# Two convolutions on 1024 x 1024 images: 36 steps of y kept on the chip, and a quarter of layer 0's low halves on GpSimd

## The chip, the cores and the metric

The kernel runs on one core of one Trainium2 chip. The metric is the device time of one execution in microseconds; three runs of the kernel before took 3039.94, 3040.13 and 3044.93 us, median 3040.13 us.

## What is computed

Eight images of 8 channels and 1024 x 1024 pixels, float32, pass through two layers, each a group norm, a 3x3 convolution of the normed image with padding, a bias, and the sum with the layer's input:

```python
def _gn(v, G=4, eps=1e-5):
    g = v.reshape(B_, G, C_ // G, H_, W_)
    m = jnp.mean(g, axis=(2, 3, 4), keepdims=True)
    s = jnp.var(g, axis=(2, 3, 4), keepdims=True)
    return ((g - m) / jnp.sqrt(s + eps)).reshape(v.shape)

x = x + _L0_conv_ref(_gn(x), L0_conv_weight, L0_conv_bias)
x = x + _L1_conv_ref(_gn(x), L1_conv_weight, L1_conv_bias)
```

So layer 0 of an image needs the moments of the whole x, and layer 1 those of the whole y, the output of layer 0.

## The kernel before

**Tasks.** Each image is cut into T = 64 steps; a step is one task of a layer: 128 partitions x 1024 pixels of result, 0.524 MB. It reads two neighbouring groups of its input, one of which the task before has read already. PE forms it with 48 matmuls of 64x512 (two groups, three products, two column offsets, four tiles of the array). The three products are the high half of the weights with the high half of the input, low with high, and high with low (L523, in the function convolve): inputs and weights are split into a float16 high half and a float16 remainder, the low half.

**Who does what for a task.** SP loads an x group (or, for layer 1, a y group) into one of INS = 4 buffers `ins`, or the group is already in `y_cache`. GpSimd adds pads to the rim columns of an x group (L827; L832 for the first and last rows). ScalarE makes the high half (split_high, L428), DVE the low half (split_low, L773, source times factor minus high half) into one of SPLITS = 6 slots of `split`. PE convolves (L534) into one of two PSUM buffers. ScalarE evacuates (L461) into one of OUTS = 4 buffers `outs`, or into `y_cache`. DVE takes the moments of y (L785), GpSimd stores (L857). For layer 1 GpSimd also writes the side column of the split (L842, semaphore `sided`, for which PE waits at L527) and copies the rim (L846). An `ins` buffer is free for the next load when its low half is done (L366).

**Chunks.** The moments of the next image's x are found from 64 chunks of that image (`x_rows`), loaded into free slots of `y_cache` or into `ins` and read by DVE (gather, L608). A chunk is as large as a group.

**Order.** Layer 0 of image 0 runs alone (64 tasks). Then image b's layer 0 and image b-1's layer 1 alternate: layer 1 runs backwards from step 63, so that the last steps of y are used first. After HEAD = 10 tasks of layer 0 come 54 pairs, pair p being step 63 - p of layer 1 and step p + 10 of layer 0, then ten tasks of layer 1. At last layer 1 of image 7 runs alone. There are 1024 tasks; splits are made LOOK = 3 tasks ahead.

**The cache.** The last CACHED = 32 steps of an image's y stay in `y_cache`; the first SEAM = T - CACHED = 32 are stored to `y` and loaded again. Pairs 0 to 21 therefore store y, pairs 31 to 53 load it. The list `room` (L102) sets how many chunks of the next image go to each of the first 50 pairs; with SEAM = 32 its condition never holds and the chunks are spread evenly. `chunk_places` (L161) says which slots of the cache are free for chunks.

**GpSimd's order.** For task n it does: store(n), take_rim(n + 2) (side column and rim), pad(n + 4).

Of the kernel before, what the change touches and what calls it, by code (L numbers as in the profile page):

```python
# [9 lines left out]
ALU = mybir.AluOpType  # L10
# [19 lines left out]
CHUNKS = 64  # L30
CACHED = 32
OWN_C, OWN_M, OWN_AM, OWN_W, OWN_R, OWN = 0, 1, 2, 3, 4, 5
# [9 lines left out]
def schedule(B, T, seam):  # L42
# [34 lines left out]
    for t in range(T - 14):  # L77
        for _ in range(2 if t < CHUNKS - T + 14 else 1):
            put(chunks, t, (1, index))
            index += 1  # L80
# [8 lines left out]
    for b in range(1, B):  # L89
# [11 lines left out]
        index = 0  # L101
        room = [0.2 if T - 1 - p <= seam and p + HEAD < seam else 1.2 for p in range(T - HEAD - 4)]  # L102
        for p in range(len(room)):
# [17 lines left out]
def conv_preact_program(nc, x, x_rows, band, delta, bias, ones, mask, own_mask, pad_mask, out, out_edge):  # L121
# [39 lines left out]
    def chunk_places(image, n):  # L161
        if image == 1:
            return CACHED - RING
        pair = (n - number[Task(1, image - 2, T - 1)]) // 2
        for first, end, i in ((5, 18, 0), (18, 33, 12), (33, 49, CACHED - RING)):

            assert i + RING + 1 <= first and end <= SEAM + i - HEAD
            if first <= pair < end:
                return i
        return None  # L170
# [27 lines left out]
    for n in sorted(chain_at):  # L198
        for item in chain_at[n]:
            if item[:2] == ("F", 1):  # L200
                finished.update(dict.fromkeys(item[2], max(finished.values()) + 1))


# [8 lines left out]
    with ExitStack() as ctx:  # L212
# [69 lines left out]
        high_done = [sem(f"high_done{l}") for l in range(2)]  # L282
        low_done = [sem(f"low_done{l}") for l in range(2)]
        sided = sem("sided")
        rim_taken = sem("rim_taken")
# [29 lines left out]
        def chunk_place(image, index):  # L315
# [8 lines left out]
            return loaded_into(k), loaded[load_at[k] % INS], 16 * transfers(k)  # L324

        def source(layer, image, g):
            if cached(layer, g):
# [9 lines left out]
        def _(sp):  # L337
# [19 lines left out]
            def load(k):  # L357

                i = load_at[k]
                if i >= INS:  # L360
# [3 lines left out]
                    else:  # L364
                        l = "xy".index(before.kind)
                        sp.wait_ge(low_done[l], place(l, before.image, before.index) + 1)  # L366
                to, signal = loaded_into(k), loaded[i % INS]
# [32 lines left out]
        def _(act):  # L400
# [6 lines left out]
            def split_high(k):  # L407
                l, b = k.layer, k.image
                for g in new_groups(k):
# [13 lines left out]
                    if i >= SPLITS:  # L423
                        before = halves[i - SPLITS]
                        act.wait_ge(conv_done, done_with(before[0], place(*before)) + 1)
                        if before[0] == 1:
                            act.wait_ge(rim_taken, place(*before) + 1)
                    nc.scalar.activation(half_of(l, b, g, 0), source(l, b, g), ACT.Identity,  # L428
                                         scale=factor[:, l, b % 2:b % 2 + 1]).then_inc(high_done[l], 1)

            def evacuate(n, k):
# [55 lines left out]
        def _(pe):  # L487
# [24 lines left out]
            def convolve(n, k):  # L512
# [8 lines left out]
                for i, (g, dg) in enumerate(order):  # L521
                    slot = half_at[l, b, g] % SPLITS
                    for part, (weights, half) in enumerate(((w_high, 0), (w_low, 0), (w_high, 1))):  # L523
# [4 lines left out]
                        if g in new and part == 2:  # L528
                            pe.wait_ge(low_done[l], place(l, b, g) + 1)
                        for dn in range(2):  # L530
# [42 lines left out]
        def _(dve):  # L573
# [195 lines left out]
            def split_low(k):  # L769
                l, b = k.layer, k.image  # L770
                for g in new_groups(k):
                    dve.wait_ge(high_done[l], place(l, b, g) + 1)
                    nc.vector.scalar_tensor_tensor(  # L773
# [37 lines left out]
        def _(pool):  # L811
# [22 lines left out]

            def take_rim(k):

                if k.step == T - 1:
                    pool.wait_ge(params_ready[1], k.image + 1)
                for g in new_groups(k):
                    at, slot = place(1, k.image, g), half_at[1, k.image, g] % SPLITS  # L840
                    pool.wait_ge(high_done[1], at + 1)
                    nc.gpsimd.tensor_copy(split[:, slot, :, :, 0], pad_split[:, k.image % 2, :, :]).then_inc(sided, 1)  # L842
                    pool.wait_ge(low_done[1], at + 1)
# [22 lines left out]
            for n, k in enumerate(tasks):  # L866
                store(n, k)
                if n + 2 < len(tasks) and tasks[n + 2].layer == 1:
                    take_rim(tasks[n + 2])
                if n + LOOK + 1 < len(tasks) and tasks[n + LOOK + 1].layer == 0:  # L870
                    pad(tasks[n + LOOK + 1])

            for s in range(OUTS):
# [111 lines left out]
```

## Time and profile before

| | |
|---|---|
| median of three runs | 3040.13 us |
| the profiled execution | 3044.61 us |
| its span in the trace | 3042.8 us |
| mean granted TensorE clock | 0.988 |
| PE, DVE, ACT, POOL busy | 91%, 88%, 76%, 28% |
| HBM traffic | 680.70 MB read, 407.37 MB written |

In the profile the engines are PE (TensorE's matmuls), PEld (its weight loads), DVE (VectorE), ACT (ScalarE), POOL (GpSimd) and SP (SyncE, which here only issues loads). L461 is line 461 of the kernel. Matmuls are pipelined, so a busy PE is not a PE at its peak. The chain of work that ended last gives 34% of the span to DMA, 33% to PE and 23% to DVE.

### The profile page before, as it was taken

How to read it: one execution, taken by the hardware profiler on the slowest of the kernel's cores; microseconds unless marked ns; L12 is line 12 of the kernel's file. 1: busy time of each engine (PE TensorE's matmuls, PEld its weight loads, DVE VectorE, ACT ScalarE, POOL GpSimd, SP SyncE). 2: the span in 40 equal slices, each digit the busy share in tenths (PEclk: the TensorE clock that was granted, in tenths of full speed). 3: DMA queues.
4: the chain of work that ended last, by engine and by line, in shares of the span. 5: the costliest groups of instructions: out<-in, count | busy, mean ns of one | idle time of the engine just before them, and what ended most of it. 6: DMA issues, size and time to landing. Idle time of an engine off the chain costs nothing.

```text
span 3042.8 us, 112915 instructions
## 1 busy us (share of the span) xinstructions
PE 2767.5 (91%) x50080; PEld 1719.7 (57%) x50080; DVE 2671.8 (88%) x3640; ACT 2308.7 (76%) x2098; POOL 866.6 (28%) x2364
## 2 busy tenths in 40 slices
PE   0577899999999999999999999999999999999998
PEld 0233565656565575545655565555655557779766
DVE  8999999998999889988999989999899988777653
ACT  0356677887787877877888778878788778888787
POOL 0111223224332333223332233322332233332332
PEclk9999999999999999999999999999999999999999
DMA  9899699999999999999999999999999999879768
GB/s 392 336 414 350 208 347 413 366 389 349 399 403 384 365 351 416 381 390 340 381 416 373 398 336 394 412 369 373 356 411 392 384 355 326 307 252 307 273 257 335
DMA packets 301401, 1095.43 MB, mean 360 GB/s; under 512 B 34160, under 2 KB 34416, under 8 KB 300912
## 3 DMA queue, kind: packets, MB, share of 16 engines
q1 hardware_dynamic: 187904, 680.09, 60.8%
q0 software_dynamic: 112000, 407.42, 33.1%
q8 instruction: 393, 6.44, 0.8%
q10 hardware_dynamic: 1008, 0.69, 0.1%
q14 instruction: 96, 0.79, 0.1%
HBM read 680.70 MB, written 407.37 MB: 358 GB/s over the span
## 4 chain that ended last, share of the span: by engine, by line
DMA 34%; PE 33%; DVE 23%; ACT 5%; POOL 2%; issue 2%; SPq 0%; ACTq 0%; DVEq 0%; POOLq 0%
PE conv L534 32%; DMA ins<-x 31%; DVE split L773 10%; DVE x_moments L608 6%; DVE y_moments L785 4%; ACT split L428 4%; POOL ins L827 2%; DMA y<-outs 1%; DMA ins<-y 1%; ACT outs L461 1%; DMA y_cache<-x_rows 1%; DVE mv_y L629 1%; DVE mv_x L623 0%; SPq L354 0%; PE stat L506 0%
## 5 line engine op out<-in xcount | busy, mean ns | idle before, releaser
L534 PE MATMUL conv<-split,w_high 64*64 64x512 f16 x32768 | 2244.5, 380 | 139.3 <-POOL split L842 76.7
L534 PEld LDWEIGHTS conv<-split,w_high 64*64 64x64 f16 x32768 | 1120.5, 107 | 840.9 <-issue 124.3
L534 PE MATMUL conv<-split,w_low 64*64 64x512 f16 x16384 | 1300.4, 378 | 0.0
L428 ACT ACTIVATE split<-ins,factor 128x1026 f16<-128x1026 f32 (+1 forms) x784 | 896.1, 1144 | 474.1 <-POOL ins L827 400.9
L773 DVE SCALAR_TENSOR_TENSOR split<-ins,factor,split 128x1026 f16<-128x1026 f32 (+1 forms) x784 | 1001.1, 1279 | 264.0 <-ACT split L428 250.9
L461 ACT ACTIVATE outs<-conv,shift,undo 128x1024 f32<-128x1024 f32 x760 | 910.7, 1198 | 165.5 <-PE conv L534 142.8
L534 PEld LDWEIGHTS conv<-split,w_low 64*64 64x64 f16 x16384 | 577.7, 107 | 327.3 <-issue 7.0
L608 DVE BATCH_NORM_STATS2 x_moments<-y_cache 128x6 f32<-128x512 f32 x940 | 595.2, 680 | 8.1 <-DMA y_cache<-x_rows 7.8
L827 POOL TENSOR_TENSOR ins<-ins,pads 128x4 f32<-128x4 f32 x520 | 210.0, 404 | 1135.7 <-DMA ins<-x 1058.5
L857 POOL DMA_DIRECT2D out<-outs x512 | 289.3, 565 | 600.6 <-ACT outs L461 583.1
L773 DVE SCALAR_TENSOR_TENSOR split<-y_cache,factor,split 128x1024 f16<-128x1024 f32 x256 | 324.7, 1271 | 41.0 <-ACT split L428 41.0
L461 ACT ACTIVATE y_cache<-conv,shift,undo 128x1024 f32<-128x1024 f32 x256 | 306.2, 1196 | 59.2 <-PE conv L534 59.1
L785 DVE BATCH_NORM_STATS2 y_moments<-outs 128x6 f32<-128x512 f32 x512 | 328.0, 683 | 16.1 <-ACT outs L461 14.6
L785 DVE BATCH_NORM_STATS2 y_moments<-y_cache 128x6 f32<-128x512 f32 x512 | 327.5, 681 | 12.1 <-ACT y_cache L461 11.5
L428 ACT ACTIVATE split<-y_cache,factor 128x1024 f16<-128x1024 f32 x256 | 290.4, 1138 | 7.2 <-DVE undo L705 7.2
L857 POOL DMA_DIRECT2D y<-outs x256 | 140.2, 548 | 359.1 <-ACT outs L461 358.5
L842 POOL COPY split<-pad_split 128x4 f16<-128x4 f16 x520 | 124.5, 239 | 0.2
L846 POOL COPY rim<-split 128x4 f16<-128x4 f16 x520 | 120.4, 232 | 4.7 <-DVE split L773 2.8
L493 PE MATMUL stat<-mv_x,ones_sb 128*128 128x4 f32 x16 | 3.3, 274 | 93.9 <-DVE mv_x L623 93.9
L493 PEld LDWEIGHTS stat<-mv_x,ones_sb 128*128 128x128 f32 x16 | 2.6, 203 | 96.8 <-issue 95.2
L608 DVE BATCH_NORM_STATS2 x_moments<-ins 128x6 f32<-128x512 f32 x84 | 53.7, 681 | 0.0
L506 PE MATMUL stat<-own,band_sb 64*64 64x1 f32 x384 | 20.6, 204 | 28.4 <-DVE own L694 28.4
(70 smaller groups left out, 312.1 us busy)
## 6 DMA issues: line engine op xcount, KB each, us to landing
ins<-x SPq DMA_DIRECT2D x520, 513.0 KB, 7.5
out<-outs POOLq DMA_DIRECT2D x512, 512.0 KB, 7.2
y_cache<-x_rows SPq DMA_DIRECT2D x470, 512.0 KB, 9.4
y<-outs POOLq DMA_DIRECT2D x256, 512.0 KB, 7.9
ins<-y SPq DMA_DIRECT2D x256, 512.0 KB, 6.6
ins<-x_rows SPq DMA_DIRECT2D x42, 512.0 KB, 6.9
y_end<-y_cache POOLq DMA_DIRECT2D x8, 512.0 KB, 6.8
ins<-y_end SPq DMA_DIRECT2D x8, 256.0 KB, 5.4
```

The costliest lines, as they stand in the source:

```text
L428: nc.scalar.activation(half_of(l, b, g, 0), source(l, b, g), ACT.Identity, scale=factor[:, l, b % 2:b % 2 + 1]).then_inc(high_done[l], 1)
L461: nc.scalar.activation(to, conv[:, n % 2, :, :], ACT.Identity, scale=scale, bias=shift[:, l, b % 2, 0:1]).then_inc(evac_done, 1)
L506: last = pe.matmul(stat[lane * HALF:(lane + 1) * HALF, l, 8 + col:9 + col], band_sb[0:HALF, of, n // 2, n % 2, :], own[0:HALF, OWN_AM, l:l ...
L534: last = pe.matmul(conv[lane * HALF:(lane + 1) * HALF, n % 2, h, :], weights[l][ks, b % 2, of, dg, dn, :], split[ks, slot, half, lane, dn: ...
L608: last = nc.vector.bn_stats(x_moments[:, at:at + 6], buffer[:, lane, :])
L629: link(nc.vector.bn_aggr(mv_y[:, :], y_moments[:, :]))
L773: nc.vector.scalar_tensor_tensor(half_of(l, b, g, 1), source(l, b, g), factor[:, l, b % 2:b % 2 + 1], half_of(l, b, g, 0), ALU.mult, ALU.s ...
L785: last = nc.vector.bn_stats(y_moments[:, at:at + 6], src)
L827: padding = nc.gpsimd.tensor_tensor(ends, ends, pads[:, b % 2, 4 * variant:4 * variant + 4].rearrange("p (l e) -> p l e", l=LANES), ALU.add)
L842: nc.gpsimd.tensor_copy(split[:, slot, :, :, 0], pad_split[:, k.image % 2, :, :]).then_inc(sided, 1)
L846: nc.gpsimd.tensor_copy(rim[:, :, :, g, 0], split[:, slot, :, :, PAIRS]).then_inc(rim_taken, 1)
L857: pool.dma_start(to, outs[:, m % OUTS, :, :]).then_inc(stored[m % OUTS], 16)
```

## The change

CACHED goes from 32 to 36, so SEAM from 32 to 28. To make room, the part of SBUF set aside for descriptors of GpSimd's DMAs is given as 1024 bytes of each partition (`SCRATCH`) where nothing was given before. The chunks of the next image are distributed anew: image 1's come two to a task in tasks 28 to 41 instead of 0 to 13; the other images' have weight 1.5 in the pairs without traffic of y and 1.15 in the others. For the groups in `shared` ScalarE, after the high half, also writes source times factor in place, and GpSimd subtracts the high half from it, in place of DVE's low half. These are, in image 0, groups 5 to 27 with an odd number and those of 29 to 64 that aren't divisible by 3 (36 groups), and in each other image groups 6, 10, ... 62 (15 groups). Last, the side column is written one task earlier, in a function of its own, and take_rim does the rim alone.

```diff
-CACHED = 32
+CACHED = 36
+SCRATCH = 1024
...
-        for _ in range(2 if t < CHUNKS - T + 14 else 1):
+        for _ in range(2 if seam <= t < seam + CHUNKS - T + 14 else 1):
...
-        room = [0.2 if T - 1 - p <= seam and p + HEAD < seam else 1.2 for p in range(T - HEAD - 4)]
+        room = [1.15 if T - 1 - p <= seam or p + HEAD < seam else 1.5 for p in range(T - HEAD - 4)]
...
-        for first, end, i in ((5, 18, 0), (18, 33, 12), (33, 49, CACHED - RING)):
+        for first, end, i in ((5, 18, 0), (18, 30, 12), (30, 38, 20), (38, 50, CACHED - RING)):
...
+    shared = [place(0, b, g) for b in range(B) for g in range(4, T + 1)
+              if (g % 4 == 2 if b else g % 2 if g <= SEAM else g % 3)]
...
+        def lower_half(layer, image, g):
+            at = place(layer, image, g)
+            if layer:
+                return low_done[1], at + 1
+            if at in shared:
+                return low_shared, shared.index(at) + 1
+            return low_done[0], at + 1 - sum(i <= at for i in shared)
...
-                        sp.wait_ge(low_done[l], place(l, before.image, before.index) + 1)
+                        sp.wait_ge(*lower_half(l, before.image, before.index))
...
+                    if l == 0 and at in shared:
+                        nc.scalar.activation(source(0, b, g), source(0, b, g), ACT.Identity,
+                                             scale=factor[:, 0, b % 2:b % 2 + 1]).then_inc(scaled, 1)
...
-                            pe.wait_ge(low_done[l], place(l, b, g) + 1)
+                            pe.wait_ge(*lower_half(l, b, g))
...
+                    if l == 0 and place(0, b, g) in shared:
+                        continue
                     dve.wait_ge(high_done[l], place(l, b, g) + 1)
...
+            def split_low(k):
+                for g in new_groups(k):
+                    at = place(0, k.image, g)
+                    if at in shared:
+                        pool.wait_ge(scaled, shared.index(at) + 1)
+                        nc.gpsimd.tensor_tensor(half_of(0, k.image, g, 1), source(0, k.image, g),
+                                                half_of(0, k.image, g, 0), ALU.subtract).then_inc(low_shared, 1)
+            def side(k):
                 if k.step == T - 1:
                     pool.wait_ge(params_ready[1], k.image + 1)
                 for g in new_groups(k):
+                    slot = half_at[1, k.image, g] % SPLITS
+                    pool.wait_ge(high_done[1], place(1, k.image, g) + 1)
+                    nc.gpsimd.tensor_copy(split[:, slot, :, :, 0], pad_split[:, k.image % 2, :, :]).then_inc(sided, 1)
...
                     take_rim(tasks[n + 2])
+                if n + LOOK < len(tasks) and tasks[n + LOOK].layer == 1:
+                    side(tasks[n + LOOK])
                 if n + LOOK + 1 < len(tasks) and tasks[n + LOOK + 1].layer == 0:
                     pad(tasks[n + LOOK + 1])
+                if n + LOOK < len(tasks) and tasks[n + LOOK].layer == 0:
+                    split_low(tasks[n + LOOK])
...
-    nc = bacc.Bacc("TRN2", target_bir_lowering=False, num_devices=1)
+    nc = bacc.Bacc("TRN2", target_bir_lowering=False, num_devices=1, dynamic_dma_scratch_size=SCRATCH)
```

## Rows read from the trace of the kernel before

**Rows 1.** The page: PE's, DVE's, ACT's, POOL's busy time; DMA traffic.
```profile
PE 2767.5 (91%) x50080; PEld 1719.7 (57%) x50080; DVE 2671.8 (88%) x3640; ACT 2308.7 (76%) x2098; POOL 866.6 (28%) x2364
...
DMA packets 301401, 1095.43 MB, mean 360 GB/s; under 512 B 34160, under 2 KB 34416, under 8 KB 300912
```
**Rows 2.** Evacuations in six stretches: ns min/median/max, first and last start, us.
```profile
L461 ACT ACTIVATE outs<-conv,shift,undo x14: 1186/1187/1207, 107.7 to 173.2; 128x1024 f32<-128x1024 f32 x14
...
L461 ACT ACTIVATE y_cache<-conv,shift,undo x32: 1184/1204/1213, 246.7 to 355.4; 128x1024 f32<-128x1024 f32 x32
...
L461 ACT ACTIVATE outs<-conv,shift,undo x35: 1187/1192/1208, 1142.0 to 1236.0; 128x1024 f32<-128x1024 f32 x35
...
L461 ACT ACTIVATE outs<-conv,shift,undo x9: 1190/1204/1205, 1241.2 to 1283.0; 128x1024 f32<-128x1024 f32 x9
...
L461 ACT ACTIVATE outs<-conv,shift,undo x15: 1186/1190/1193, 1307.0 to 1386.4; 128x1024 f32<-128x1024 f32 x15
...
L461 ACT ACTIVATE y_cache<-conv,shift,undo x32: 1204/1205/1209, 2669.5 to 2830.5; 128x1024 f32<-128x1024 f32 x32
```
**Rows 3.** Busy us by stretch: PE, PEld, DVE, ACT, POOL; clock, DMA share, GB/s.
```profile
1142.00:1235.00 93.00, 88.93 (x1624) 47.74 (x1620) 87.30 (x111) 74.30 (x69) 29.33 (x84) 1.00 1.03 416
1235.00:1283.00 48.00, 47.66 (x884) 25.82 (x880) 47.19 (x62) 40.90 (x39) 12.32 (x38) 1.00 0.99 370
1307.00:1386.00 79.00, 74.45 (x1360) 39.35 (x1356) 72.57 (x92) 61.37 (x57) 21.56 (x56) 1.00 1.01 389
...
2560.00:2830.00 270.00, 270.00 (x4997) 218.93 (x4993) 195.48 (x208) 233.43 (x209) 81.51 (x230) 1.00 0.85 291
```
**Rows 4.** The chain that ended last, near 1340 us: start, us, what.
```profile
1335.13 6.85 DMA ins<-x
...
1342.52 1.16 ACT split L428
1343.71 1.30 DVE split L773
```
**Rows 5.** The same chain in the stage of image 0.
```profile
259.52 1.20 DVE y_moments L785 x2
260.71 1.19 DVE x_moments L608 x2
261.90 1.19 DVE split L773
```
**Rows 6.** The page's groups: busy us, mean ns, idle before: DVE's low halves.
```profile
L773 DVE SCALAR_TENSOR_TENSOR split<-ins,factor,split 128x1026 f16<-128x1026 f32 (+1 forms) x784 | 1001.1, 1279 | 264.0 <-ACT split L428 250.9
```
**Rows 7.** GpSimd's pads (ns min/median/max), and instructions in order of time: start, us.
```profile
L827 POOL TENSOR_TENSOR ins<-ins,pads x520: 187/202/1345, 100.2 to 2821.3; 128x4 f32<-128x4 f32 x174
L832 POOL TENSOR_SCALAR ins<-ins,pads x15: 1580/1847/2576, 337.3 to 2821.5; 128x511 f32<-128x511 f32 x15
...
337.09 1.27 DVE L773 SCALAR_TENSOR_TENSOR split<-ins,factor,split 128x1026 f16<-128x1026 f32 x1
...
337.27 2.58 POOL L832 TENSOR_SCALAR ins<-ins,pads 128x511 f32<-128x511 f32 x1
...
2821.45 1.58 POOL L832 TENSOR_SCALAR ins<-ins,pads 128x511 f32<-128x511 f32 x1
...
2822.57 1.27 DVE L773 SCALAR_TENSOR_TENSOR split<-ins,factor,split 128x1024 f16<-128x1024 f32 x1
```
**Rows 8.** ScalarE in order of time, near 1258 us: start, us.
```profile
1257.03 1.21 ACT L461 ACTIVATE outs<-conv,shift,undo 128x1024 f32<-128x1024 f32 x1 [0.19 <-PE conv L534]
1258.14 1.14 ACT L428 ACTIVATE split<-ins,factor 128x1026 f16<-128x1026 f32 x1
1259.63 1.21 ACT L461 ACTIVATE y_cache<-conv,shift,undo 128x1024 f32<-128x1024 f32 x1 [0.35 <-PE conv L534]
```
**Rows 9.** Stores from outs in 1142 to 1236 us: from issue to landing.
```profile
DMA to landing us min/median/max: 7.1/8.3/8.9
```
**Rows 10.** Who waited for whom: us in total, times, longest us.
```profile
PE conv L534 <- POOL split L842: 76.7, 65, 2.1
```

More of the change, by code:

```diff
@@ L283, in conv_preact_program @@
         low_done = [sem(f"low_done{l}") for l in range(2)]
+        scaled = sem("scaled")
+        low_shared = sem("low_shared")
         sided = sem("sided")
@@ L833, in pad @@
                     padding.then_inc(padded, 1)
-            def take_rim(k):
+            def split_low(k):
[6 more added lines that the diff above has]
+            def side(k):
                 if k.step == T - 1:
@@ L839, in take_rim @@
                 for g in new_groups(k):
+                    slot = half_at[1, k.image, g] % SPLITS
+                    pool.wait_ge(high_done[1], place(1, k.image, g) + 1)
+                    nc.gpsimd.tensor_copy(split[:, slot, :, :, 0], pad_split[:, k.image % 2, :, :]).then_inc(sided, 1)
+            def take_rim(k):
+                for g in new_groups(k):
                     at, slot = place(1, k.image, g), half_at[1, k.image, g] % SPLITS
-                    pool.wait_ge(high_done[1], at + 1)
-                    nc.gpsimd.tensor_copy(split[:, slot, :, :, 0], pad_split[:, k.image % 2, :, :]).then_inc(sided, 1)
                     pool.wait_ge(low_done[1], at + 1)
```

## The prediction

> **What bounds the kernel now.** I read the page first, then the running busy time by stretch, then the spacing of the evacuations, then the chain of waits. The page shows four resources close together: PE 91%, DVE 88%, ACT 76%, while DMA moves 360 GB/s on average over the whole span [rows 1]. So an average says nothing; each stretch has to be read. The useful clock is the start of ScalarE's evacuations, one per task. In the last image's stage, where no next image's chunks are loaded, 32 evacuations of layer 0 start from 2669.5 to 2830.5 us: 161.0 / 31 = 5.19 us a pair of tasks (one of each layer) [rows 2]. PE is busy 270.0 of 270 us there [rows 3]: 5.19 us is PE's floor. In the stage of image 3 (every stage of images 1 to 6 has this pattern; the next image's begins 359 us later) the 54 pairs fall into zones:
>
> A, pairs 0 to 21: 35 evacuations from 1142.0 to 1236.0, 94.0 / 34 × 2 = 5.53 us a pair [rows 2]. DMA moves 416 GB/s at share 1.03 [rows 3]. A pair moves one x group, two stores and 64/50 = 1.28 chunks, 4.28 transfers of 0.524 MB, each 0.524 MB / 416 GB/s = 1.26 us: 5.39 us. A is bound by bandwidth, 1.026 times its pure need.
> B, pairs 22 to 30: 9 evacuations from 1241.2 to 1283.0, 5.22 us a pair [rows 2]. y neither leaves nor comes (3.28 transfers, 370 GB/s); PE is busy 47.66 of 48 us [rows 3]: PE's floor.
> C, pairs 31 to 49: 15 from 1307.0 to 1386.4, 5.67 us a pair [rows 2]. y is loaded back, 4.28 transfers again, but at 389 GB/s [rows 3]. The chain shows why: DMA 6.85, high half 1.16, low half 1.30 us, then the next DMA, with the pad between [rows 4]: the four buffers of ins go round at their latency, 1.05 times the pure bandwidth.
> The last four pairs go at about 5.25. Evacuations of image 3's stage reach pair 54 after 299 us.
>
> The stage of image 0 is different: from 262 to 306 us the chain is DVE alone, three steps of 1.19 to 1.20 us a task (low half, moments of y, one chunk) [rows 5]; 14 evacuations in 107.7 to 173.2 us are 5.04 us a task [rows 2], with two chunks a task.
>
> **The change part by part.**
> 1. CACHED 32 to 36. Four steps of y an image are neither stored nor reloaded: 32 stores and 32 loads, 33.6 MB of 1095.4 [rows 1]. Zone A ends at pair 17, C begins at 35, B grows from 9 to 17 pairs.
> 2. Chunk weights 1.15 and 1.5: 64 chunks over 33 × 1.15 + 17 × 1.5 = 63.45 give 1.16 a pair in A and C, 1.51 in B. A and C need 4.16 × 1.26 = 5.24 us, B 3.51 × 1.26 = 4.4 us. With the ratios found now, A becomes 5.24 × 1.026 = 5.38 us; C is 5.24 at best and 5.24 × 1.05 = 5.51 at worst, and I take 5.45. B stays at 5.22 if DVE permits: its steps follow each other at 1.19, so 1.19 × (2 low + 1 y + 1.51 chunk − 0.25 moved) = 5.07, under PE. Without part 3 it would be 5.37: the two parts need each other. Sum: 18 × 5.38 + 17 × 5.22 + 15 × 5.45 + 4 × 5.25 = 288.3 against 299: 10.7 us an image, six images, **64 us**. Image 7 loads no chunks and is at PE's floor: nothing. The new places of chunks in the cache keep the same ring of four; nothing.
> 3. GpSimd subtracts for 36 groups of image 0 and 15 of each other, 141 in all; DVE loses 141 × 1.28 = 180 us [rows 6]. ScalarE gains 141 scalings of 1.14 [rows 8]: a pair in B costs it 2 × (1.19 + 1.09) + 0.29 = 4.9 us, under 5.19, so free. What a subtract of 128x1026 takes on GpSimd no row shows. Below lies DVE's 1.28. Above, the nearest row is GpSimd's own tensor_scalar over 511 elements, 1.58 us, against 0.19 for 4 elements [rows 7]: 2.74 ns an element, so 0.19 + 1022 × 2.74 = 3.0 us. I take 3.0; two inputs may cost more, so the upper bound is 4.5. The Trainium skill, GPSIMD Engine Reference, section 3.1, has 4497 ns for a tensor_tensor of 2048; by that the subtract would be about 2.3 us, the spare time below would be 1.6 us, and R1 would have half its chance.
> PE waits for the result. In B, ScalarE starts an evacuation at 1257.03, ends the high half at 1259.28, and the next evacuation (1259.63 to 1260.84) can push the scaling to either side of it [rows 8]: the subtract starts at 1260.5 if the scaling goes first. PE reads the low half in the last sixth of the task whose evacuation is at 1257.03 + 3 × 2.6 = 1264.8, so at 1264.4. The budget is 3.9 us: 3.0 fits with 0.9 to spare.
> Behind the subtract on GpSimd are the next task's store, side column and pad. In A a store lands after 8.3 us, issued 1.6 us after its evacuation began; the buffer is wanted after 4 × 2.76 = 11.1 us. Slack is 1.2 us [rows 9]. A subtract ends 6.4 to 7.6 us after an evacuation and the next store was due at 4.2: 2.2 to 3.4 late, less 1.2 slack and less the 1.4 us that PE has over ScalarE: 0 to 0.8 us, five times an image. On SP, loads queue behind a buffer that is released 3 us later (chunks and y loads too). With small stalls on the low half I take 3 us an image lost, bounds 0 and 12.
> 4. side moves ahead of take_rim by a task. PE now waits for it 65 times, 76.7 us [rows 10], because GpSimd sits in the pad of a late x. That wait goes; what is late next is DMA itself, as A and C need more than 5.19. I take 3 us an image back (bounds 0 and 8): it cancels the loss of part 3.
> 5. Image 0: 28 tasks with three transfers (now 3.8 us) at 3.85; 14 with two chunks, DVE 1.19 × (1 + 2 + 1/3) = 4.0, at 4.05; 8 at 3.1 and 14 at 3.3, ScalarE's 1.19 + 1.09 + 2/3 × 1.1 = 3.0 and the chain: 236 us. The same 64 tasks now take from 107.7 to 355.4 and one task more, 250 [rows 2]. **14 us** (bounds 0 and 25).
> 6. The scratch of 1024: no row shows how often its size binds. Four stores at most are in flight, since outs has four buffers. Taken as nothing; upper bound in the rivals. The Trainium skill, DMA: Bandwidth & Descriptors, says descriptors are 16 B and lie in rings in SBUF: 64 places, while this trace moves about nine packets a store on each of 16 queues, so four stores would fit.
>
> The profiled execution took 3044.6 us, 1.8 around its span of 3042.8; 3044.6 − 64 − 14 = 2966.6. It lies 4.5 us above the median of the runs, 3040.1; carried over, 2962. I say **2964 us**.
>
> **The rivals.**
> R1, slower: PE waits for GpSimd's low half. Trigger: subtract plus its waits above the budget of 3.9. GpSimd's small reads beside a DVE low half stretch to 1.3 us, and its tensor_scalar took 2.58 instead of 1.58 after a DVE low half had begun [rows 7]. Two such stretches make 3.0 into 5.3 or so: 1.4 us over, × 105 = 147 us: 3109 us. It undoes the gain of 78 from 3.9 + 78/105 = 4.6 us. Against: the tensor_scalar that started at 2821.45 kept its 1.58 although a DVE low half began in it [rows 7]. Chance 0.12.
> R2: DVE waits in its turn. If a DVE low half that begins while GpSimd subtracts is held until its end, it loses 1.5 us on average, 141 times 212 us, more than the 180 saved. B would go at 5.07 + 0.25 × 1.5 = 5.45 us, 4 us an image, image 0's gain would go: 2964 + 24 + 14 = about 3002. Against: at 2822.57 a low half began 0.46 us before the end of GpSimd's operation and took its usual 1.27 [rows 7], though that one has a single input. Chance 0.10. This is the rule of the Trainium skill, SBUF — State Buffer, "Who interferes with whom": a DVE operation with two SBUF inputs and a GpSimd operation that reads block each other, whoever is second. GpSimd's stretched operations agree with it; DVE's half isn't seen.
> R3: the latency of the ring eats it. The moved x groups hold their ins buffer 3 us longer, one x in four; if A and C keep 5.53 and 5.67, only the eight pairs that join B gain, 8 × 0.35 = 3 us an image: 3040 − 17 − 14 = about 3010. Chance 0.13.
> R4: everything hides and PE's floor holds: 54 × 5.22 = 282, 17 us an image, 102 in all, and 20 in image 0: 2918 us. Chance 0.12.
> R5: the change doesn't do what it says, as the scratch holds too few descriptors. With two stores in flight each costs (0.57 + 8.3) / 2 = 4.4 us, a pair of A 8.9 instead of 5.38: 18 × 3.5 × 7 images = 440 us, about 3400; with three a pair is 5.9, and 68 us are lost, about 3032. Chance 0.05, mostly slower.
>
> **How the numbers follow.** Forecast 0.48 (2935 to 2995), R1 0.12, R2 0.10, R3 0.13, R4 0.12, R5 0.05. The range must leave out no more than 0.2: from 2918 to 3025 leaves out R1, most of R5 and the edges of R2 and R3. A measurement here can tell about 0.2% (6 us). Faster: forecast 0.48, R4 0.12, R3 0.13, 0.09 of R2 and 0.01 of R5 = 0.83; within 0.2%: 0.01 of R2, 0.02 of R1 and 0.01 of R5 = 0.04; slower: 0.10 of R1 and 0.03 of R5 = 0.13.
>
> **What the profile afterwards would show.** 224 stores and 224 loads of y, about 1062 MB. Evacuations in A at 5.38 a pair, B 5.22, C 5.45; a period of 348 us instead of 359. DVE's busy time near 2490, ScalarE's near 2470. GpSimd's subtract, 141 times, near 3.0 us: above 4.6 means R1, and then PE's idle time is released by GpSimd's subtract. DVE low halves above 1.3 us mean R2. PE's waits for side gone. Store issues far over 0.57 us, or ScalarE waiting long for stores, mean R5. Wrong at the root would be: A and C unchanged although the bytes have gone.

## The result, and the profile after

The changed kernel takes 3008.05 us in the median of four runs (3007.27 to 3009.35), the kernel before beside it 3040.03: a ratio of 0.990, 95% interval 0.988 to 0.992. That is 32 us saved, where the prediction said 76. It lies inside the stated range, but the forecast gain was more than twice the measured one.

The page of the changed kernel, the lines that answer to [rows 1], and two groups of its part 5:

```profile
span 3006.3 us, 112962 instructions
...
PE 2761.4 (92%) x50080; PEld 1664.7 (55%) x50080; DVE 2505.9 (83%) x3499; ACT 2439.9 (81%) x2239; POOL 1162.0 (39%) x2473
...
DMA packets 292185, 1061.87 MB, mean 353 GB/s; under 512 B 33136, under 2 KB 33392, under 8 KB 291696
...
L864 POOL TENSOR_TENSOR split<-ins,split 128x1026 f16<-128x1026 f32 x141 | 288.8, 2048 | 124.5 <-ACT ins L450 124.4
...
L450 ACT ACTIVATE ins<-ins,factor 128x1026 f32<-128x1026 f32 x141 | 160.6, 1139 | 0.0
```

All that the change moves has moved: 33.6 MB are gone, DVE lost 166 us, ScalarE gained 131. GpSimd's subtract takes 2.05 us, not 3.0.

Evacuations of the changed kernel in the stage of image 3, the view of [rows 2]: pairs 5 to 17, part of B, and C; and the first evacuations of image 1's and image 7's stages:

```profile
L483 ACT ACTIVATE outs<-conv,shift,undo x27: 1187/1193/1209, 1134.5 to 1203.4; 128x1024 f32<-128x1024 f32 x27
...
L483 ACT ACTIVATE outs<-conv,shift,undo x10: 1192/1204/1206, 1224.3 to 1271.2; 128x1024 f32<-128x1024 f32 x10
...
L483 ACT ACTIVATE outs<-conv,shift,undo x16: 1187/1190/1205, 1292.0 to 1374.6; 128x1024 f32<-128x1024 f32 x16
...
L483 ACT ACTIVATE outs<-conv,shift,undo x81: 1185/1204/1208, 391.8 to 711.9; 128x1024 f32<-128x1024 f32 x81
...
L483 ACT ACTIVATE outs<-conv,shift,undo x73: 1187/1204/1208, 2520.2 to 2800.0; 128x1024 f32<-128x1024 f32 x73
```

Read as in the prediction: pairs 5 to 17 go at 68.9 / 26 × 2 = 5.30 us (before 5.53), B at 46.9 / 9 = 5.21, C at 82.6 / 15 = 5.51 in this image and 5.61 in the mean of six. Six image periods take (2520.2 − 391.8) / 6 = 354.7 us each, where before took 359.4 (from 396.1 to 2552.7).

The table has, for the profiled execution of each kernel, the mean us of a pair over images 1 to 6 between starts of evacuations; "head" is the time from the last task of a stage to the first pair of the next, "image 0" from its first to its last evacuation of layer 0, "image 7" its stage up to layer 1's last task.

| kernel | 0-4 | 5-17 | 18-21 | 22-30 | 31-34 | 35-49 | 50-53 | head | period | image 0 | image 7 |
|---|---|---|---|---|---|---|---|---|---|---|---|
| before | 5.58 | 5.57 | 5.62 | 5.17 | 5.82 | 5.65 | 5.29 | 31.1 | 359.4 | 247.7 | 309.6 |
| changed | 5.92 | 5.32 | 5.20 | 5.21 | 5.19 | 5.61 | 5.44 | 31.8 | 354.7 | 244.0 | 312.2 |
| c_none | 5.74 | 5.32 | 5.13 | 5.22 | 5.42 | 5.60 | 5.41 | 30.6 | 352.3 | 245.6 | 308.9 |
| d_img0 | 5.73 | 5.35 | 5.14 | 5.21 | 5.42 | 5.61 | 5.38 | 30.6 | 353.0 | 243.8 | 310.8 |
| e_dve | 5.97 | 5.25 | 5.28 | 5.29 | 5.46 | 5.64 | 5.35 | 31.9 | 355.7 | 249.1 | 307.6 |
| f_mid | 5.81 | 5.29 | 5.17 | 5.21 | 5.19 | 5.50 | 5.37 | 30.6 | 350.2 | 242.0 | 310.1 |
| l_even | 5.86 | 5.53 | 5.20 | 5.19 | 5.19 | 5.64 | 5.25 | 30.3 | 355.0 | 245.5 | 307.6 |
| q_c35 | 5.60 | 5.36 | 5.30 | 5.23 | 5.63 | 5.66 | 5.38 | 30.7 | 354.8 | 244.8 | 309.3 |
| n_dummy | 5.81 | 5.30 | 5.38 | 5.26 | 5.78 | 5.67 | 5.35 | 31.3 | 357.5 | 249.9 | 311.0 |
| g_ins5 | 5.25 | 5.37 | 5.37 | 5.23 | 5.39 | 5.40 | 5.36 | 30.1 | 348.1 | 244.2 | 307.4 |
| j_ring | 5.26 | 5.56 | 5.44 | 5.19 | 5.21 | 5.45 | 5.26 | 30.4 | 350.5 | 244.8 | 309.5 |
| i_best | 5.21 | 5.39 | 5.30 | 5.21 | 5.27 | 5.33 | 5.39 | 30.0 | 346.1 | 241.0 | 309.3 |

So pairs 5 to 34 did what was forecast. Pairs 35 to 49 did not move, and the first five pairs, the head and image 7 got worse. Each row is one execution, and the first five pairs scatter most: two kernels with the schedule of before (a_scratch and b_side, below) take 5.78 and 5.79 us there instead of 5.58, and in l_even the images range from 5.44 to 6.30. A difference of 0.2 us in that column says something only where several kernels agree.

Who waited for whom in the changed kernel, in total, times and longest:

```profile
PE conv L556 <- ACT outs L483: 50.0, 51, 3.6
PE conv L556 <- ACT y_cache L483: 42.8, 51, 2.4
...
PE conv L556 <- POOL split L864: 14.3, 9, 3.1
```

PE's 77 us of waiting for the side column [rows 10] are gone. PE waits for evacuations instead: 93 us, where before it was 45 + 4. It hardly waits for GpSimd's subtract. That shift is no sign of the moved groups: with none of them moved (c_none, below) PE waits 51 + 53 us for evacuations.

### The profile page after: what moved, and what is told of

Its sections match the earlier page's. It is cut to its first block, busy times and chain, and to the rows that moved or that the text cites. A ratio compares the mean times of both kernels' runs of the same rounds, so it can differ in the third digit from the quotient of the medians.

```text
span 3006.3 us, 112962 instructions
## 1 busy us (share of the span) xinstructions
PE 2761.4 (92%) x50080; PEld 1664.7 (55%) x50080; DVE 2505.9 (83%) x3499; ACT 2439.9 (81%) x2239; POOL 1162.0 (39%) x2473
## 4 chain that ended last, share of the span: by engine, by line
PE 44%; DMA 25%; DVE 15%; ACT 8%; issue 4%; POOL 3%; SPq 0%; ACTq 0%; DVEq 0%
PE conv L556 43%; DMA ins<-x 18%; DVE split L797 5%; DMA y<-outs 5%; DVE x_moments L630 4%; DVE y_moments L809 3%; ACT split L446 3%; ACT ins L450 2%; ACT y_cache L483 2%; POOL split L864 2%; DMA ins<-y 1%; ACT outs L483 1%; POOL ins L851 1%; DMA y_cache<-x_rows 1%; DVE mv_y L651 1%
## 5 line engine op out<-in xcount | busy, mean ns | idle before, releaser
L483 ACT ACTIVATE outs<-conv,shift,undo 128x1024 f32<-128x1024 f32 x728 | 871.8, 1198 | 142.0 <-PE conv L556 118.7
L797 DVE SCALAR_TENSOR_TENSOR split<-ins,factor,split 128x1026 f16<-128x1026 f32 (+1 forms) x611 | 779.6, 1279 | 164.9 <-ACT split L446 158.9
L809 DVE BATCH_NORM_STATS2 y_moments<-y_cache 128x6 f32<-128x512 f32 x576 | 368.2, 680 | 140.4 <-ACT y_cache L483 138.4
L797 DVE SCALAR_TENSOR_TENSOR split<-y_cache,factor,split 128x1024 f16<-128x1024 f32 x288 | 365.9, 1273 | 46.3 <-ACT split L446 46.3
L809 DVE BATCH_NORM_STATS2 y_moments<-outs 128x6 f32<-128x512 f32 x448 | 287.2, 683 | 116.9 <-ACT outs L483 115.6
L483 ACT ACTIVATE y_cache<-conv,shift,undo 128x1024 f32<-128x1024 f32 x288 | 344.5, 1196 | 40.3 <-PE conv L556 39.9
L874 POOL COPY split<-pad_split 128x4 f16<-128x4 f16 x520 | 167.8, 324 | 454.6 <-ACT split L446 436.3
L864 POOL TENSOR_TENSOR split<-ins,split 128x1026 f16<-128x1026 f32 x141 | 288.8, 2048 | 124.5 <-ACT ins L450 124.4
L851 POOL TENSOR_TENSOR ins<-ins,pads 128x4 f32<-128x4 f32 x520 | 164.2, 316 | 408.1 <-DMA ins<-x 333.8
L450 ACT ACTIVATE ins<-ins,factor 128x1026 f32<-128x1026 f32 x141 | 160.6, 1139 | 0.0
```

The source lines that it names most:

```text
L450: nc.scalar.activation(source(0, b, g), source(0, b, g), ACT.Identity, scale=factor[:, 0, b % 2:b % 2 + 1]).then_inc(scaled, 1)
L483: nc.scalar.activation(to, conv[:, n % 2, :, :], ACT.Identity, scale=scale, bias=shift[:, l, b % 2, 0:1]).then_inc(evac_done, 1)
L797: nc.vector.scalar_tensor_tensor(half_of(l, b, g, 1), source(l, b, g), factor[:, l, b % 2:b % 2 + 1], half_of(l, b, g, 0), ALU.mult, ALU.s ...
L809: last = nc.vector.bn_stats(y_moments[:, at:at + 6], src)
L851: padding = nc.gpsimd.tensor_tensor(ends, ends, pads[:, b % 2, 4 * variant:4 * variant + 4].rearrange("p (l e) -> p l e", l=LANES), ALU.add)
L864: nc.gpsimd.tensor_tensor(half_of(0, k.image, g, 1), source(0, k.image, g), half_of(0, k.image, g, 0), ALU.subtract).then_inc(low_shared, 1)
```

## The experiments

The kernels stand in four groups, each measured on one chip beside the kernel before (its median 3040.4, 3041.9, 3043.1 and 3041.0 us). Ratios are to that kernel, with 95% intervals. In short: **T1**, the moved groups cost what the saved transfers give; **T2**, the round trip of four ins buffers sets the slow pairs, whoever subtracts; **T3**, the side column's move is the gain.

### The parts alone

**a_scratch**, the kernel before with

```diff
-    nc = bacc.Bacc("TRN2", target_bir_lowering=False, num_devices=1)
+    nc = bacc.Bacc("TRN2", target_bir_lowering=False, num_devices=1, dynamic_dma_scratch_size=1024)
```

> The kernel before with only the descriptor scratch made 1024 bytes. Both theories below leave the time at 3040 us within 6. Only if the small scratch holds stores back does it get slower, and then GpSimd's store issues exceed 0.57 us or ScalarE waits for stores more than the 12 us of before.

Measured: 3031.9 us, ratio 0.998 (0.996 to 0.999). That is 2 us under the band of 3034 to 3046 that was expected. The small scratch holds nothing back; R5 falls. Of the 8.5 us between the medians, 5.5 are found at the very end of the program (last section), the rest is within the noise. Its store issues take 566 ns, 565 before:

```profile
L857 POOL DMA_DIRECT2D out<-outs x512 | 289.7, 566 | 564.0 <-ACT outs L461 544.3 <-ACT outs L457 15.2 <-issue 2.2
```

**b_side**, the kernel before with the side column in a function of its own, for task n + 3:

```diff
                     take_rim(tasks[n + 2])
+                if n + LOOK < len(tasks) and tasks[n + LOOK].layer == 1:
+                    side(tasks[n + LOOK])
```

> The kernel before with only the side column written one task earlier. Theory T1 (the moved groups cost what the saved transfers give: ScalarE's added scaling stands before an evacuation, and ins buffers are held longer) says that most of the change's gain is due to the cache, so this alone gives 0 to 10 us: 3030 to 3040, with PE's 77 us of waits for the side column gone and found again behind DMA. Rival T3 (the side move is what gained) says 3010 to 3020.

Measured: 3040.1 us, ratio 0.999 (0.998 to 1.001). Nothing, though the waits for the side column are gone. Where they went is in PE's list: with the side moved, PE waits for ScalarE's evacuations.

```profile
PE conv L534 <- ACT outs L461: 91.4, 72, 3.7
...
PE conv L534 <- ACT y_cache L461: 41.1, 37, 1.9
```

Those were 45.0 and 4.0 us before. T3 falls: taking one wait away only let the next one show.

**c_none**, the changed kernel with no group moved:

```diff
     shared = [place(0, b, g) for b in range(B) for g in range(4, T + 1)
-              if (g % 4 == 2 if b else g % 2 if g <= SEAM else g % 3)]
+              if False]
```

> The changed kernel with no group moved: DVE makes all low halves, ScalarE does no scaling. Theory T1: the first five pairs of an image go back from 5.9 to about 5.5 us, the pairs 35 to 49 from 5.6 to at most 5.45; pairs 18 to 34 are bound by DVE near 5.37 instead of 5.2; image 0 near 250 us; about 3000 to 3008 in all. Theory T2 (the round trip of four ins buffers sets pairs 35 to 49 whoever subtracts, and caching only shifts the border of that zone): pairs 35 to 49 stay at 5.6, pairs 18 to 34 lose, about 3015 to 3025.

Measured: 2991.7 us, ratio 0.984 (0.982 to 0.987). **The change without its GpSimd part is 16 us faster than with it.** Against the changed kernel c_none has, in the table, the first five pairs 0.18 us a pair faster, the head 1.2 and image 7 3.3 us, while pairs 31 to 34 are 0.23 slower. The head and the first five pairs are where m_noside and d_img0 (5.69 and 5.73, head 30.6) agree with it. Pairs 35 to 49 stay at 5.60, as T2 said. Both theories missed the time, 3000 to 3008 and 3015 to 3025, as both had DVE bind pairs 18 to 34 near 5.37: only 31 to 34 went there, 18 to 30 stayed at 5.13 and 5.22.

**d_img0**, groups moved in image 0 alone:

```diff
-              if (g % 4 == 2 if b else g % 2 if g <= SEAM else g % 3)]
+              if b == 0 and (g % 2 if g <= SEAM else g % 3)]
```

> The changed kernel with groups moved in image 0 alone (36 of 141). T1: images 1 to 6 as in the run with none moved, image 0 as in the changed kernel: 2995 to 3003. T2: 3012 to 3020. The difference to the run with none moved is what the 36 groups of image 0 are worth: I expect 3 to 8 us for them.

Measured: 2994.7 us, ratio 0.985 (0.983 to 0.987). The 36 groups of image 0 are worth nothing that can be told from none (image 0: 243.8 against 245.6 us), where 3 to 8 us had been expected. The cost is in the other 105.

**m_noside**, as c_none with take_rim and its place as before:

> No group moved, CACHED 36, the side column written where it was before. On the kernel before, moving it gave nothing. If it is worth nothing here too, 2990 to 2994, and the whole gain is the cache's. If it pays once DMA no longer binds every pair, 2998 to 3012, with PE's waits for the side column back at 50 us or more.

Measured: 2993.7 us, ratio 0.984 (0.982 to 0.986), as c_none. PE waits 45.7 us for the side column again, at no cost. The side's move is worth nothing in either kernel.

**l_even**, as c_none with even weights:

```diff
-        room = [1.15 if T - 1 - p <= seam or p + HEAD < seam else 1.5 for p in range(T - HEAD - 4)]
+        room = [1.2 for p in range(T - HEAD - 4)]
```

> No group moved, CACHED 36, chunks of images 2 to 7 spread evenly again (1.28 a pair). If the uneven weights matter as the prediction had them (0.12 transfers of 1.26 us a pair in 33 pairs, less DVE's 0.27 us in the 17 middle ones), the even spread costs pairs 5 to 17 0.15 us each and gives back up to 0.1 in the middle: about the same, 2991 to 3000. If the weights carried the gain, 3010 or more.

Measured: 3005.7 us, ratio 0.988 (0.986 to 0.990), between the two ranges: the uneven weights are worth 12 us against m_noside on the same chip, 14 against c_none. Pairs 5 to 17 rise from 5.32 to 5.53, by 0.21 us, where the count of transfers, 0.12 of 1.26 us, gives 0.15; pairs 31 to 34 give 0.23 back.

### What a moved group costs

**e_dve**, the changed kernel with the subtraction on DVE, from the source that ScalarE has scaled:

```diff
                     if l == 0 and place(0, b, g) in shared:
+                        dve.wait_ge(scaled, shared.index(place(0, b, g)) + 1)
+                        nc.vector.tensor_tensor(half_of(0, b, g, 1), source(0, b, g),
+                                                half_of(0, b, g, 0), ALU.subtract).then_inc(low_shared, 1)
                         continue
```

and with GpSimd's call of split_low taken out.

> The changed kernel with ScalarE's scaling of all 141 groups kept, but the subtraction made by DVE, and GpSimd relieved of it. The last runs show that moving the groups costs about 16 us net. Theory T1a (ScalarE's scaling, 1.14 us ahead of an evacuation, is the price): the time stays at 3003 to 3010, as GpSimd's part was harmless. Theory T1b (GpSimd's place is the price: its stores, side columns and pads stand behind a wait and a 2 us subtract): back to 2990 to 2996, the first five pairs at 5.74 and image 7's stage at 309.

Measured: 3015.1 us, ratio 0.991 (0.989 to 0.992), above both ranges. Taking the work off GpSimd does not help: the changed kernel's ratio was 0.990, and c_none, whose DVE makes as many low halves, takes 23 us less. T1b, that GpSimd's place is the price, falls. DVE waits for the scaling here, so this kernel alone doesn't part ScalarE's time from the later low half. The next pair does.

**q_c35**, c_none with CACHED = 35, the control, and **n_dummy**, the same with ScalarE scaling 141 groups for nobody:

```diff
+        spare = sb("spare", [P, LANES, PAIRS + 1], F16)
...
-                        nc.scalar.activation(source(0, b, g), source(0, b, g), ACT.Identity,
+                        if shared.index(at):
+                            act.wait_ge(scaled, shared.index(at))
+                        nc.scalar.activation(spare[:, :, :], source(0, b, g), ACT.Identity,
```

> No group moved, CACHED 35, four ins buffers: the control for the next kernel and for the run with five buffers. One cached step fewer costs what theory gives a step, some 2 us an image: 2995 to 3003. Pairs 35 to 49 at 5.6 as with 36.

> As the control with CACHED 35, but ScalarE also scales the 141 groups, into a tile that nobody reads; DVE makes every low half from the source without waiting for it, only the ins buffer's next load waits for it too. It adds work and computes the same. If ScalarE's occupation is the price: 15 to 25 us over the control, the ten head tasks and first five pairs slower as in the changed kernel. If the later low half or the later release is: within 5 us of the control.

Measured: 3011.2 us, ratio 0.990 (0.988 to 0.992), and 3027.9 us, ratio 0.995 (0.994 to 0.997). **ScalarE's 1.14 us of occupation, 141 times, costs 17 us by itself**, with every low half made by DVE and nothing waiting for the scaling but the reload of its source. That reload was not held up by it either: in the trace of n_dummy each of the 141 scalings ends before the low half of the same group, by 0.27 us or more, so no buffer came free later on its account. First five pairs (6 us in six images), image 0 (5), head (4) and pairs 31 to 34 (4) carry the cost; pairs 5 to 17 give 5 back. One cached step fewer, 35 for 36, cost 19 us (on another chip; 2.5 us an image in the traces), more than my 12, and q_c35 lies above the 2995 to 3003 expected: that I leave open.

The mechanism can be read in the changed kernel's trace, ScalarE and then PE in order of time in a head of ten layer-0 tasks (start, us, idle before and who ended it):

```profile
1446.64 1.15 ACT L446 ACTIVATE split<-ins,factor 128x1026 f16<-128x1026 f32 x1 [0.50 <-POOL ins L851]
1447.69 1.14 ACT L450 ACTIVATE ins<-ins,factor 128x1026 f32<-128x1026 f32 x1
1448.73 1.19 ACT L483 ACTIVATE outs<-conv,shift,undo 128x1024 f32<-128x1024 f32 x1
```

```profile
1448.75 0.60 PE L556 MATMUL conv<-split,w_high 64*64 64x512 f16 x8
1449.97 0.63 PE L556 MATMUL conv<-split,w_high 64*64 64x512 f16 x8 [0.62 <-ACT outs L483]
```

ScalarE idled 0.5 us for a late x, then made the high half and the scaling, and only then evacuated. The evacuation that PE needs for its PSUM buffer came at 1448.73, and PE stood 0.62 us. Before pair 35 of the stage of image 3, at 1288.79 us, nothing is late: ScalarE has 0.35 us to spare in a task, and the same scaling is absorbed within two tasks. From 1425 to 1487 us, a head and five pairs, PE waited 4.4 us for these evacuations; in c_none, in the matching stretch from 1417 to 1476, 1.0:

```profile
PE conv L556 <- ACT outs L483: 4.4, 5, 2.0
```

```profile
PE conv L556 <- ACT outs L483: 1.0, 3, 0.5
```

This shows a place, not the whole price. Summed over the six periods PE stands still 6 us longer in the changed kernel than in c_none (72 against 66) and in n_dummy than in q_c35 (85 against 78), while the periods are 15 and 16 us longer. The other 9 us are in PE's busy time. The granted clock can account for much of that. In the six periods of the changed kernel the lower level of 1.2 GHz was granted eight times, for 27 us, in c_none three times, for 10; in n_dummy seven times, for 24, in q_c35 four, for 14. In the changed kernel PE had stood 1.9 to 3.6 us just before each of the eight. What is lost at half the clock is at most half of the time at it, so up to 9 us and up to 5 us of these differences. How much of the clock's share the moved groups cause and how much the execution does is not shown: d_img0, as fast as c_none, was at 1.2 GHz for 20 us, and e_dve, 23 us slower, for 7.

**f_mid**, groups moved in images 1 to 7 only where y does not travel:

```diff
-              if (g % 4 == 2 if b else g % 2 if g <= SEAM else g % 3)]
+              if (g % 4 == 2 and 29 <= g <= 46 if b else g % 2 if g <= SEAM else g % 3)]
```

> The changed kernel with the groups moved in images 1 to 7 only where y is neither stored nor loaded (groups 30, 34, 38, 42), image 0 as in the changed kernel. If a moved group costs only where stores or loads of y run beside it, images 1 to 6 take 351 to 352.5 us each (pairs 31 to 34 at 5.19, the first five at 5.74), in all 2985 to 2992. If it costs everywhere, four groups of fifteen cost 4 us of the 16: about 2998.

Measured: 2975.9 us, ratio 0.978 (0.976 to 0.979). Against d_img0 the 28 groups of the middle gain 19 us; adding the other 77 (the changed kernel) loses 32. The gain shows in pairs 31 to 34, 5.19 instead of 5.42, 6 us in six images, where 1.5 chunks a pair had put DVE behind, and in pairs 35 to 49 behind them, 5.50 instead of 5.61, 10 us. Why those gain, which have no moved group, is not shown. I had expected 2985 at best.

### The ring of ins buffers

**j_ring**, the kernel before with one more buffer (and the small scratch), and **g_ins5**, c_none with one more buffer and CACHED = 35:

```diff
-INS = 4
+INS = 5
```

> The kernel before with a fifth ins buffer and the small scratch, CACHED still 32, nothing else. Theory T2 (ring latency binds the pairs that load y, and the first five): those pairs from 5.65 to about 5.45, the first five from 5.6 to 5.3, pairs 5 to 21 stay at 5.55, bound by bandwidth: 3005 to 3015. Rival (bandwidth everywhere outside pairs 22 to 30): 3030 as with the scratch alone.

> The kernel with no group moved, with a fifth ins buffer and CACHED 35 to make room for it. Theory T2 (four buffers going round at their latency set pairs 35 to 49 at 5.6 us): five buffers bring these pairs to 5.2 to 5.35, 4 us an image, and with the first five pairs 26 to 32 us in all: 2960 to 2968. Rival (bandwidth sets them, 4.16 transfers at a lower rate than assumed): 5.6 as before, 2992 to 2998, CACHED 35 costing a little.

Measured: 2984.7 us, ratio 0.981 (0.979 to 0.983), and 2964.2 us, ratio 0.974 (0.973 to 0.975). One more buffer in the kernel before gives more than the whole change: 47 us against a_scratch, and against q_c35, the kernel of g_ins5 with four buffers, it gives the same 47 (each pair on two chips). For j_ring that is 20 us below the range expected. The gain is where T2 put it: the first five pairs from 5.58 to 5.26 (a_scratch 5.78), pairs 31 to 34 from 5.82 to 5.21 and pairs 35 to 49 from 5.65 to 5.45, while pairs 5 to 17 keep 5.56. Expected for pairs 31 to 49 was 5.45. The evacuations of pairs 35 to 49 in the stage of image 3, in c_none (83.9 / 15 = 5.59 us a pair) and in g_ins5 (81.1 / 15 = 5.41):

```profile
L483 ACT ACTIVATE outs<-conv,shift,undo x16: 1187/1192/1205, 1282.0 to 1365.9; 128x1024 f32<-128x1024 f32 x16
```

```profile
L483 ACT ACTIVATE outs<-conv,shift,undo x16: 1185/1203/1205, 1274.6 to 1355.7; 128x1024 f32<-128x1024 f32 x16
```

The rate of DMA in these pairs tells that it was not bandwidth (busy us by stretch, the columns of [rows 3]; the changed kernel, g_ins5, and j_ring, which moves the bytes of the kernel before and whose 406 GB/s stand against 389 there):

```profile
1292.00:1375.00 83.00, 79.64 (x1458) 43.12 (x1452) 73.31 (x95) 69.74 (x65) 31.08 (x66) 1.00 1.02 390
```

```profile
1274.00:1356.00 82.00, 79.51 (x1472) 43.61 (x1468) 79.03 (x101) 67.50 (x62) 23.24 (x61) 1.00 1.02 407
```

```profile
1281.00:1364.00 83.00, 79.65 (x1464) 45.79 (x1460) 78.07 (x100) 66.48 (x61) 19.90 (x61) 1.00 1.01 406
```

The DMA share is 1.02, 1.02 and 1.01; only the rate, 390 against 407 GB/s and 416 in the changed kernel's pairs 5 to 17, shows that the queues could do more.

**o_all5**, the changed kernel with INS = 5 and CACHED = 35; **p_ins6**, f_mid with INS = 6 and CACHED = 34:

> The changed kernel with five ins buffers and CACHED 35, all 141 groups moved. If a moved group costs by holding one of four buffers longer, a fifth takes the cost away: 2950 to 2958, no slower than with 51 fewer or more moved. If by ScalarE's time: 2968 to 2980, 15 or so above the run with only the middle groups moved.

> Six ins buffers, CACHED 34, middle groups moved. If the ring still binds pairs 35 to 49 (5.33 us with five), they go to 5.25 and the time to 2945; if bandwidth has taken over, the lost cached step costs more: 2955 to 2962.

Measured: 2962.7 us, ratio 0.973 (0.972 to 0.975), and 2959.7 us, ratio 0.973 (0.971 to 0.974). The first lies between its two ranges. With five buffers moving all 141 groups comes out even with moving none (2964.2). But i_best, next, which leaves out the 77 groups outside the middle, takes 2952.8 on another chip, 8 us less by the ratios, whose intervals just overlap: with five buffers those 77 may still cost something, where with four (f_mid against the changed kernel) they cost 32 us. So the price of ScalarE's scaling hangs on the ring: with a fifth buffer most of it goes. A sixth buffer leaves pairs 35 to 49 at 5.33, as i_best has them with five, and the cached step that makes room for it costs more than it gives.

**i_best**, f_mid with INS = 5 and CACHED = 35:

> A fifth ins buffer with CACHED 35, and in images 1 to 7 only the groups 30, 34, 38, 42 moved to GpSimd; image 0 as in the changed kernel. The fifth buffer gave 27 us without moved groups, and the four groups an image gave 16 against the run with none moved. If the two gains are separate (latency of the ring; DVE's load in the middle pairs), 2948 to 2955 us. If both only relieved the same wait, 2960 to 2966.

Measured: **2952.8 us, ratio 0.971 (0.969 to 0.973)**, the fastest, 87 us under the kernel before. Most of both gains add up.

### Image 0

**h_img0**, the changed kernel with image 1's chunks in the tasks of before:

```diff
-        for _ in range(2 if seam <= t < seam + CHUNKS - T + 14 else 1):
+        for _ in range(2 if t < CHUNKS - T + 14 else 1):
```

> The changed kernel with image 1's chunks two to a task in tasks 0 to 13, as in the kernel before, in place of tasks 28 to 41. In the changed kernel tasks 28 to 41 took 4.78 us each, where I had put 4.05. If that is the loop over SP, where the x load stands behind a chunk load that waits for DVE, tasks 0 to 13 go to 4.9 and tasks 28 to 41 to 3.2: image 0 239 to 243 us against 244, 3004 to 3008 in all. If two chunks a task are simply DVE's work, the same. The prediction's 236 us needs both.

Measured: 3003.6 us (2995.4 to 3008.2), ratio 0.986 (0.984 to 0.989). Image 0 takes 237.3 us instead of 244.0, tasks 28 to 41 3.00 instead of 4.78 and tasks 0 to 13 5.23 instead of 3.80; 2.5 us are given back in the passage to image 1. In c_none, too, tasks 28 to 41 take 4.73: there DVE has 4 × 1.19 = 4.8 us of work. In the changed kernel DVE has 4.0 (it is busy 37.9 of the 47 us from 233 to 280), and the chain goes another way:

```profile
238.53 7.22 DMA ins<-x
...
247.11 1.14 ACT ins L450
248.25 1.10 ACT y_cache L483
...
249.37 1.29 DVE y_moments L809 x2
250.66 2.38 DVE x_moments L630 x4
...
253.06 0.33 SPq L372
...
253.43 7.30 DMA ins<-x
```

The chunk load of SP (L372) waits until DVE has read an older chunk, the next x load stands behind it in SP's queue, and ScalarE's scaling comes before the evacuation whose moments DVE takes before it reads the chunks. One round, from load to load, is 14.9 us for three tasks. The time of the whole kernel moved by 4 us, within the two intervals; so the order of image 0's chunks shows in its stage and is not settled in the total.

## Why the prediction was wrong, by its own steps

The forecast was 78 us in the trace and the trace gave 36.5. Of what is missing, images 1 to 6 have 36 us, image 0 has 10 and image 7 has 3; the end and the start of the program and small rests gave 7 back. The period of images 1 to 6 was to fall by 10.7 us and fell by 4.7. From the table, pairs times difference: first five +1.7, 5 to 17 −3.3, 18 to 21 −1.7, 22 to 30 +0.4, 31 to 34 −2.5, 35 to 49 −0.6, 50 to 53 +0.6, head +0.7 us.

1. **The cache and the weights (parts 1 and 2).** Right where the step moved pairs into the middle zone and where bandwidth binds: pairs 5 to 17 at 5.32 (forecast 5.38), 18 to 34 at 5.2 (5.22). l_even shows the effect of the weights there, 0.21 us a pair for 0.15 by the count. This is the step that failed most: with no group moved (c_none) the period fell by 7.1, so 3.6 of the 6.0 us an image that are missing, 22 us in all, are here. **Wrong for C**: I scaled 5.24 by its old ratio, 1.05, and then took 5.45. But the chain there [rows 4] had already shown a round trip of four buffers, and this one didn't shrink with the transfers per pair: 5.61, above even the 5.51 that I had called the worst. A fifth buffer brings it to 5.40 and the rate of DMA from 390 to 407 GB/s. **Wrong for the first five pairs**: I counted them to A. Their chunks go through ins, so the ring binds them too: 5.25 with five buffers against 5.74 (c_none) and 5.60 (q_c35) with four. Rival R3 named the ring, and its 3010 us are near the 3008 measured, but that is luck: it blamed the moved groups, yet pairs 35 to 49 stay at 5.6 with no group moved at all, and it kept pairs 5 to 17 at 5.53, which fell to 5.32.
2. **The moved groups (part 3).** I called ScalarE's scaling free, as 4.9 us of work fit into 5.19, and feared GpSimd's lateness. It is the other way round. ScalarE's occupation costs 17 us alone (n_dummy); where the trace was read, a high half starts late, behind a late x, and the evacuation that PE waits for stands behind the scaling. The average load said nothing about that. The term "3 us an image lost" had about the right size, 2.4 and 3.3 us more in image 7 (c_none), 16 to 18 us in all, but the wrong cause, and I cancelled it with part 4.
3. **The side column (part 4)**: the 3 us an image back didn't come. The 77 us of waiting went from GpSimd to ScalarE in PE's list; b_side and m_noside show that the move is worth nothing.
4. **Image 0 (part 5)**: 3.7 us instead of 14. Tasks 28 to 41 took 4.78 us where DVE's 4.0 stood in the sum; the loop over SP's queue, above, was not seen.
5. **The scratch (part 6)**: no store held back, but 5.5 us gained at the end (below), which the sum didn't have.
6. **R1 and R2** didn't come. The subtract takes 2.05 us on average, below my 3.0. The estimate of 2.3 us, worked out from the Trainium skill, GPSIMD Engine Reference, section 3.1, was nearer. GpSimd's subtract was never stretched beyond 2.15 us; a few DVE low halves were (1.82 at most, 1.32 before). Only five low halves began while a subtract ran. With 0.06, 0.16, 0.29, 0.35 and 0.73 us of it left they took 1.27, 1.27, 1.37, 1.44 and 1.82 us. With the rule of the Trainium skill, SBUF — State Buffer, "Who interferes with whom", that the second one waits, this agrees on DVE's side as well. So R2 did not fail because the two don't hinder each other, but because in this schedule they hardly ever met, which the prediction had not worked out:

```profile
L797 DVE SCALAR_TENSOR_TENSOR split<-ins,factor,split x611: 1209/1276/1820, 102.1 to 2995.2; 128x1026 f16<-128x1026 f32 x95, 128x1024 f16<-128x1024 f32 x58
...
L864 POOL TENSOR_TENSOR split<-ins,split x141: 1986/1998/2152, 116.1 to 2782.6; 128x1026 f16<-128x1026 f32 x141
```

In the traces' spans the 36.5 us saved are: six periods 28, image 0 3.7, the end 5.5, the start 1, layer 1 of image 7 1, less 2.6 in the stage of image 7 and what the rounding leaves.

Open: why the step from 35 to 36 cached steps is worth 18 us and not 3 (the forecast moves two pairs by 0.2 us each, half a microsecond an image); how much DVE's relief gives back of what a moved group costs; why the middle groups speed up pairs 35 to 49; how much of the moved groups' cost is the lower clock; and whether image 0's old chunk order would help i_best.

## What to carry to other kernels

Where a DMA's share of busy time is one but its rate is under the best rate seen in the same trace, and no engine is full there (in pairs 22 to 30 of the kernel before PE was), look for a ring of buffers that goes round at its latency: one more buffer, 47 us, gave more here than the whole change, 33.6 MB less traffic and 141 offloaded operations, 32 us, and as much as the change without the offloading, 48. Judge work that is added to an engine by what stands behind it in that engine's order when its input is late, not by its average load; and try it first only in the stretch where the relieved engine is the one that binds, here the middle pairs. A wait that names one releaser moves to the next when that one is taken away: time it alone before giving it a share of the sum.

## What the runs showed of the hardware that I had not expected

The end of the program is 5.5 us shorter with the small descriptor scratch. The last instruction of the kernel before (span 3042.8) and of a_scratch (span 3029.9), from the timeline:

```profile
3033.85 0.55 POOL L862 DMA_DIRECT2D out_edge<-rim_out  x1 [0.52 <-ACT rim_out L469]
```

```profile
3026.45 0.55 POOL L862 DMA_DIRECT2D out_edge<-rim_out  x1 [0.23 <-issue]
```

From the issue of the last store to the end of the span is 9.0 us in one and 3.5 in the other, and in the first DMA is idle in most of it. From the end of the last evacuation to the end of the span it is 10.3 us in the kernel before and b_side, and 4.7 to 4.8 in all the others, which have the small scratch. What runs in that time no view shows.
